# The order in which GpSimd issues gathers, results, lists and weights in one slot of a mixture-of-experts kernel

## What was changed

In a slot GpSimd now issues the first gather (`b + 2`) ahead of everything else. The second gather stays behind the second half of weights. The first half of weights of load `u + 2` moves from behind `put(b)` to the end of the slot, behind the scatters of `enlist` and the two list fetches. Loop after the slots: unchanged.

```diff
         for s in range(-1, LAG + NU):
             u = s - LAG
             b = 2 * u
+            if u >= -1:
+                gather(b + 2)
             if s + 2 < NT:
                 base(s + 2)
             if u >= 1:
                 put(b - 1)
             if u >= -1:
                 weights_b(u + 1)
-                gather(b + 2)
                 gather(b + 3)
             if u >= 0:
                 if s < NT:
                     shift(s)
                 put(b)
-                weights_a(u + 2)
             else:
                 if 2 <= s <= LEAD:
                     enlist(s - 2)
@@
             if u >= -2:
                 slots(b + 4)
                 slots(b + 5)
-            if -2 <= u < 0:
                 weights_a(u + 2)
```

## What the kernel has to compute

```python
mod = (_silu(L0_c) @ L0_wmod).reshape(16, 6, 1, -1)
sa, ca, ga, sb, cb, gb = (mod[:, 0], ..., mod[:, 5])
# ga, gb: sign kept, magnitude at least 0.25
h = _layernorm(x) * (1 + ca) + sa
x = x + ga * (causal mean of h over the rows before and with it)
h = _layernorm(x) * (1 + cb) + sb
# ffn: gate_w (8,1024), expert_w (8,1024,1024), expert_b (8,1024)
probs = softmax(h @ gate_w.T);  weights, selected = top_k(probs, 2)
for e in range(8):
    out = out + (h @ expert_w[e].T + expert_b[e]) * comb[:, e:e + 1]
x = x + gb * out
```

## The kernel as it stood

| | |
|---|---|
| median of 3 runs | 1624.73 us |
| profiled execution, its own time | 1619.9 us |
| span of the slowest core (5) in it | 1618.1 us |
| spans of the eight cores | 1583.8 to 1618.1 us |
| PE busy (4120 matmuls) | 1408.8 us, 87% |
| DVE, POOL, ACT busy | 683.3, 609.2, 327.3 us |
| queue of the indirect transfers | 226.81 MB, 49.9% of 16 engines' span |
| granted clock of TensorE, mean, core 5 | 0.927 |

### One profiled run, no edit

One profiled execution on the slowest core, in us unless ns is written; L12 is line 12 of the kernel. 1 busy time (PEld: TensorE's weight loads), 2 busy tenths in 40 slices (PEclk: granted clock), 3 DMA queues, 4 the chain that ended last, 5 costly groups with the idle time before them and its releaser, 6 DMA issues.

```text
span 1618.1 us, 14477 instructions; the slowest of 8 cores (1583.8 to 1618.1 us)
## 1 busy us (share of the span) xinstructions
PE 1408.8 (87%) x4120; PEld 701.0 (43%) x4120; DVE 683.3 (42%) x1740; ACT 327.3 (20%) x475; POOL 609.2 (38%) x437
## 2 busy tenths in 40 slices
PE   5895676598989989798999998989899999899996
PEld 2332344254445444444444444545454444444442
DVE  0107876354455445354454455544333322222221
ACT  0001333222222222221222222212211111111110
POOL 0011554434344443434344434353332434244331
PEclk9897766699999999899999999989999999999998
DMA  7773343767777667676776776676767786767262
GB/s 238 229 259 117 99 110 95 241 200 194 223 208 223 196 207 206 185 224 190 220 202 214 201 228 195 199 200 207 239 177 216 218 255 146 204 139 224 29 177 39
DMA packets 55294, 306.38 MB, mean 189 GB/s; under 512 B 14368, under 2 KB 14496, under 8 KB 44704
## 3 DMA queue, kind: packets, MB, share of 16 engines
q0 software_dynamic: 38016, 226.81, 49.9%
q1 hardware_dynamic: 15472, 60.82, 11.9%
q10 hardware_dynamic: 1728, 17.83, 3.4%
HBM read 297.94 MB, written 72.00 MB: 229 GB/s over the span
## 4 chain that ended last, share of the span: by engine, by line
PE 53%; DMA 29%; DVE 6%; issue 6%; POOL 3%; ACT 1%; DVEq 0%; POOLq 0%; ACTq 0%; SPq 0%
PE ps L271 39%; DMA hG<-h1s,lt 19%; DMA slots<-vals,posI 6%; PE ps L204 4%; PE ps L264 3%; PE ps L213 3%; DMA wsl<-wmod 3%; PE ps L245 2%; DVE xm L419 2%; DMA lt<-slots,rowsI 1%; PE ps L222 1%; PE ps L235 1%; POOL out L846 1%; POOL wsl L820 1%; POOL slots L770 1%
## 5 line engine op out<-in xcount | busy, mean ns | idle before, releaser
L271 PE MATMUL ps<-wsl,hT 128*128 128x512 f32 x2272 | 1015.2, 604 | 0.9 <-ACT hT L693 0.9
L271 PEld LDWEIGHTS ps<-wsl,hT 128*128 128x128 f32 x2272 | 434.2, 195 | 513.6 <-issue 513.6
L573 DVE TENSOR_TENSOR yb<-ps,wsl 128x512 f32<-128x512 f32 x142 | 98.0, 691 | 529.8 <-PE ps L271 529.1
L846 POOL DMA_INDIRECT out<-yb,lt x71 | 133.0, 1873 | 254.7 <-DVE yb L579 215.5
L693 ACT COPY hT<-ps 128x512 f32<-128x512 f32 x142 | 77.4, 587 | 555.0 <-PE ps L264 555.0
L788 POOL DMA_INDIRECT lt<-slots,rowsI x71 | 78.8, 1109 | 263.0 <-DMA slots<-vals,posI 250.6
L264 PE MATMUL ps<-cst,hG 128*128 128x128 f32 x568 | 84.6, 298 | 105.2 <-DMA hG<-h1s,lt 103.4
L757 POOL TENSOR_TENSOR xb<-xt,bbc 128x1024 f32<-128x1024 f32 x32 | 83.7, 2615 | 132.3 <-DMA xt<-x 112.2
L264 PEld LDWEIGHTS ps<-cst,hG 128*128 128x128 f32 x568 | 71.9, 154 | 132.4 <-issue 132.4
L820 POOL DMA_INDIRECT wsl<-WA,widx x46 | 46.8, 1017 | 211.2 <-DVE widx L508 193.6
L213 PE MATMUL ps<-xm,triR 128*128 128x512 f32 x128 | 78.4, 745 | 47.7 <-DVE xm L419 47.4
(11 more groups left out here) (97 smaller groups left out, 858.5 us busy)
## 6 DMA issues: line engine op xcount, KB each, us to landing
wsl<-wmod ACTq DMA_DIRECT2D x11, 1536.0 KB, 8.8
xt<-x SPq DMA_DIRECT2D x32, 512.0 KB, 6.2
out<-x SPq DMA_DIRECT2D x32, 512.0 KB, 4.9
h1s<-h SPq DMA_DIRECT2D x32, 512.0 KB, 10.2
wsl<-wmod SPq DMA_DIRECT2D x5, 1536.0 KB, 10.2
lt<-slots,rowsI POOLq DMA_INDIRECT x71, 3.4
hG<-h1s,lt POOLq DMA_INDIRECT x71
out<-yb,lt POOLq DMA_INDIRECT x71
```

Source lines behind the costliest of these rows:

```text
L271: return mm(bank(j, og)[:, :], hT[:, s * D + k * 128: s * D + (k + 1) * 128], wsl[:, w * WS + k * D + og * 512: w * WS + k * D + og * 512 ...
L573: tt(yb[:, o:o + 512], bank(j, og)[:, :], wsl[:, w * WS + 8 * D + og * 512: w * WS + 8 * D + og * 512 + 512], ALU.add).then_inc(sem, 1)
L846: eng.indirect_dma_start(out=out[:, :], out_offset=token(j), in_=yb[:, (j % 3) * D:(j % 3 + 1) * D], in_offset=None, compute_op=ALU.add).t ...
```

## Measured

Run time went down by 6.2%.

The changed kernel takes 1531.37 us (median of 4 runs, lowest 1529.03), against 1630.45 us for the kernel before on the same chip. The ratio is 0.9376, with a 95% interval of 0.9306 to 0.9447.

A forecast was written before the change was run, and what follows sets the result against it. TensorE was taken as the busy engine in the steady slots, held up by late gathered rows. 85 us of waits plus 30 us of clock, less 35 us, gave a net 80 us: forecast 1545 us, range 1508 to 1596.

The forecast's parts named there:

- Waits for rows would go: In the steady slots, about 90% of TensorE's 94.7 us of waits for gathered rows (hG) should go: 85 us.
- The clock would come back: Products after a wait, 15.43 us against 13.74 us elsewhere: some 1.5 us for each of 20 waits, 30 us.
- 35 us would be lost to a denser stream of transfers: Shorter slots must move the same bytes and some waits become waits for weights or rows: 35 us taken off.
- the sum's 115 us: The forecast's two gains in the slots, 85 us of waits and 30 us of clock, before 35 us are taken off.
- How it would come about: In GpSimd's slot, scatters meet no fresh weight transfer; list fetches at about 830, gather at 834, some 14 us earlier, landing near 853.
- The rival: In slots loading both halves the DMA queue bounds; the earlier gather queues behind the first half; only 20 us go, about 1605 us.

## Looking back

### Why the prediction was right, and where its mechanism was not

**Cause of the outcome.** Call the time from a gather's issue to the transposes of its rows its flight, and the time from its issue to the moment when TensorE could have begun them its lead. In the old order the rows of the next block were asked for behind 2.5 MB of weights: their flight was 17.4 us (core 5, mean of 18 slots), against a lead of 13.9 us. TensorE ran dry 3.47 us in a slot, and behind the longer of these waits its products ran at a lower clock. In the changed kernel those 2.5 MB are issued behind the gather, and the flight is 10.2 us. TensorE's waits ahead of transposes fell from 74.0 to 19.7 us (mean of eight cores, over the 25 slots, from the first block to block 50), and the rest of that stretch from 892.8 to 869.5 us. With the order changed but the second half of weights put back directly ahead of the gather, the kernel took 1621.2 us, waits 74.5 us. With the old order and no loads of weights in those slots it took 1511.17 and 1532.59 us, waits 3.0 us, where the kernel with its loads took 1600.7 us on the same chip.

**Waits for rows would go: right in size.** The forecast took 85 of 94.7 us on core 5. The trace has 77.0 us over 300 to 1290 us (94.7 to 17.7), and 71.5 us if the wait of 5.6 us at the first block, which came ahead of 300 us in the changed kernel, is counted (94.7 to 23.2). That it came so near is in part luck, since the size was reckoned from a gather 14 us earlier with an unchanged flight, and neither came.

**The clock would come back: right in total, not for each wait.** The forecast took 30 us, 1.5 us for each of 20 waits. On core 5 the stretch from the first block to block 50, less its waits, went from 894.69 to 868.38 us, 26.3 us. The granted clock over 800 to 1000 us went from 0.96 to 1.00, the full 2.4 GHz. The Trainium skill, page "TensorE: Matmul & The Clock Gate", section "Part 1: The HAM clock gate", says that idleness throttles the array to half rate and activity releases it; the trace agrees that the slow products stood behind waits. But not behind each. The forecast set 15.43 us for 32 products after a wait against 13.74 us elsewhere, and that second block stood behind a wait too. TensorE's timeline of the kernel before, core 5:

```profile
787.95 1.06 PE L264 MATMUL ps<-cst,hG 128*128 128x128 f32 x8 [2.95 <-DMA hG<-h1s,lt]
788.85 13.90 PE L271 MATMUL ps<-wsl,hT 128*128 128x512 f32 x32
...
867.33 1.06 PE L264 MATMUL ps<-cst,hG 128*128 128x128 f32 x8 [3.04 <-DMA hG<-h1s,lt]
868.23 15.60 PE L271 MATMUL ps<-wsl,hT 128*128 128x512 f32 x32
```

Of the 19 waits that the first blocks of the later 24 slots with pairs have there, six of 1.11 to 2.95 us were followed by products of 13.90 us, and thirteen of 3.04 to 8.24 us by products of 14.53 to 15.84 us, 19 us in all above 13.90 for each. The changed kernel kept shorter waits at these blocks, and only one, of 2.45 us, had slower products behind it (15.01 us).

**35 us would be lost to a denser stream of transfers: too much.** Of the sum's 115 us, the change brought 99 us (1630.45 to 1531.37). What it lost is visible on core 5: 23.2 us of waits stayed, where the forecast had allowed 9.7, and the stretch from block 50 to block 70, behind the pairs, took 4.2 us more (0.7 us on the mean of eight cores). The queue did carry the same bytes in less time, 222 GB/s and not 211 over 800 to 1000 us, at a DMA share of 0.76 and not 0.70. This is the mis-sized term: 16 us and not 35. It puts the forecast, 1545 us, 14 us too high, since the forecast also started from 1624.73 us and not from 1630.45.

**How it would come about: wrong in two steps.** The forecast had the list scatters landing at once, since no fresh weight transfer stood ahead of them, the lists fetched some 10 us earlier and the gather issued 14 us earlier, with an unchanged flight of 19 us. In the changed kernel GpSimd waits longer for the scatters, 13.02 us where it was 8.54 us; over the stretches of the pairs on core 5 its total rose from 246.6 to 304.7 us. What stands ahead of them now is the second half of weights and a result: these were issued at 786.64 and 794.66, the second half's packets started until 801.1, and the scatters, issued at 796.56 and 797.83, landed about 811. And the gather leaves 9.8 us ahead of need, not more but less than the 13.9 us of before; it arrives since its flight is 7 us shorter. The forecast held the flight fixed and let the gather leave further ahead of need; in the changed kernel the flight fell and the lead did not grow.

**But both halves of the change are needed.** With the gather moved to the head of the slot alone, the kernel took 1588.95 us: a shorter flight (7.5 us), but the scatters stood behind the first half of weights, and the gather left 6.4 us ahead of need. With the first half of weights moved to the end alone, 1585.53 and 1593.69 us: a long lead (17.5 us), but a flight of 18.6 us. They bring the waits from 74.0 to 48.5 and 37.8 us. The gains over the 25 slots, 27.4 and 37.5 us, add to 65 and not to the 77.7 us of both moves together, and the rest of the stretch stayed at 891 to 892 us with each, against 892.8 before and 869.5 with both. The clock did come back in part with each: the time at half clock fell from 75 us to 41 and 43 us, and to 16 us with both. What hid it is the clock level 0.81, at which the cores stood for 53 and 45 us on the mean in those two runs, and for none in the kernels before and after. It does not need a wait: with the gather first alone core 5 had none from 300 to 600 us, and stood at 0.81 in 346 to 358 us. On cores 2 and 3, which had only 4 us of it with the gather first alone, the rest was 883.2 and 885.3 us, against 891.6 and 890.1 before and 870.7 and 871.5 with both moves.

**That the gather is the first of the slot is not the point.** With GpSimd's sum and the first result issued ahead of it, and still the second half of weights behind it, the kernel took 1531.35 and 1533.91 us, as the changed one did.

**The rival's mechanism was there, its price was not.** The forecast named as its rival that the earlier gather would simply queue behind the first half of weights, and only 20 us would go. It does queue there: it was issued 2.4 us behind the first half, and on core 5 its packets started from 823.5 us on, as the first half's last ones did, at 824.3 us. But 2 MB ahead of it leave a flight of 10.2 us, about its lead of 9.8 us, and 99 us went.

### What to carry to other kernels

Where small transfers that somebody waits for share a queue with megabytes that are wanted a whole slot later, read from the trace both the lead of the small one (issue to need) and its flight (issue to use); issuing it earlier does not help if the bytes ahead of it move with it. Give each small transfer its place ahead of the large one, for every link of the chain (here the scatter, the list fetch and the gather), since mending one link won 40 us of 99 here. And count the clock as a term by itself, from the time at each granted level and not as a fixed price for each wait: here the shorter waits cost no clock, and in two runs a third level, 0.81, hid what was won.

### What the runs showed of the hardware that was not expected

- Transfers issued by one engine were carried out close to the order of issue, so the place among the issues decided when data landed: the same gather was in flight 10.2 us with the second half of weights issued behind it and 20.1 us with it issued ahead, and in the second case the packets started in the order first half, second half, rows (from 807.9, 815.3 and 822.3 us on). The Trainium skill, page "DMA: Bandwidth & Descriptors", section "Two DMAs through the same engine are not ordered", says that within one queue of one DMA engine descriptors start in order, and that a later one may complete before an earlier one has finished writing. The packets agree as far as starting goes, within about 1 us over the 16 engines; no run here shows a completion out of order.
- The list scatters are small, yet their landing is where GpSimd spent most of its waiting, 304.7 us in the changed kernel's pairs on core 5. In the old order without weights in the queue it waited 2.1 to 3.5 us there on core 5, the first time apart (12.3 us).
- The granted clock can be low with no wait ahead of it. In the old order without loads, core 6 stood at a steady 0.81 while TensorE was busy all the time, and core 4 of the same die at 1.00. Windows of core 6, then core 4, columns as in the earlier trace rows:

```profile
1150.00:1190.00 40.00, 40.00 (x89) 17.99 (x88) 18.35 (x53) 4.32 (x6) 10.16 (x9) 0.81 0.56 159
...
1150.00:1190.00 40.00, 39.14 (x110) 18.53 (x109) 11.53 (x12) 7.52 (x10) 18.51 (x16) 1.00 0.84 242
```

  It lies between the two levels of 1.2 and 2.4 GHz. The Trainium skill, page "TensorE: Matmul & The Clock Gate", section "Part 1: The HAM clock gate", names a peak-current limiter that holds a whole die at 13/16, which is 0.81, under dense products; the size agrees with these rows, and that two of four cores of a die stood at it and two did not differs, where the measurement decides.
- The level of 0.81 came and went in pairs of cores. With the gather first alone, cores 4 and 5 dropped to it together six times between 340 and 560 us, for about 15 us each time, cores 2 and 3 together once, for 4 us; the mean clock of core 5 over 300 to 600 us was 0.92, with no wait shown. What sets this level off is open; it touches the rest of that run (905.7 us on core 5, mean of eight cores 891.0), not the waits.
